# The last list of a Taylor series: blocks of eight powers with a squared matrix in place of 74 products in a row

## The diff under test

The 75 terms are split into ten blocks of eight. TensorE forms the vector's first seven further powers, `X[1]` to `X[7]`, unscaled, and between them three squarings of the matrix, up to its eighth power `MT[3]`; ScalarE copies both out of PSUM. VectorE forms each block's weighted sum, `B[j]`, by 65 multiply-adds with constants. Then nine turns go from the last block to the first: a product by the eighth power on TensorE, a multiply-add on VectorE. The segment sum now goes to bank 7; the copy into `DL` behind it is unchanged and reads bank 3.

```diff
+STEP = 8
+TAIL = TERMS - LISTS
+BLOCKS = -(-TAIL // STEP)
+    def weight(j, i):
+        w = 1.0
+        for k in range(i):
+            w *= ratios_py[LISTS + 2 + j * STEP + k]
+        return w
...
@@ tensor
-                        with pe.Fori(0, TERMS - LISTS - 1) as i:
-                            pe.wait_ge(x_r, i + 1)
-                            pe.matmul(bank[2][0:P, 0:C], MT[:, :], X[:, :], start=True, stop=True).then_inc(g_mm, 1)
-                        pe.wait_ge(x_r, TERMS - LISTS + 1)
-                        pe.matmul(bank[3][0:P, 0:C], SEG[:, :], ACC[:, :], start=True, stop=True).then_inc(sums_mm, 1)
+                        pe.wait_ge(mt_r, 1)
+                        pe.transpose(bank[4][0:P, 0:P], MT[0][:, :], ident[0:P, 0:P]).then_inc(pw_mm, 1)
+                        for i in range(1, STEP):
+                            pe.wait_ge(x_r, i)
+                            pe.matmul(bank[2][0:P, 0:C], MT[0][:, :], X[:, i - 1, :], start=True, stop=True).then_inc(x_mm, 1)
+                            if i <= 3:
+                                pe.wait_ge(pw_r, i)
+                                if i < 3:
+                                    pe.matmul(bank[6][0:P, 0:P], MT[i - 1][:, :], M[i - 1][:, :], start=True, stop=True)
+                                pe.matmul(bank[5][0:P, 0:P], M[i - 1][:, :], MT[i - 1][:, :], start=True, stop=True).then_inc(pw_mm, 1)
+                        pe.wait_ge(pw_r, 4)
+                        for i in range(BLOCKS - 1):
+                            pe.wait_ge(y_r, i + 1)
+                            pe.matmul(bank[3][0:P, 0:C], MT[3][:, :], B[:, BLOCKS - 1 - i, :], start=True, stop=True).then_inc(y_mm, 1)
+                        pe.wait_ge(y_r, BLOCKS)
+                        pe.matmul(bank[7][0:P, 0:C], SEG[:, :], B[:, 0, :], start=True, stop=True).then_inc(sums_mm, 1)
+
+                    @block.scalar
+                    def _(act):
+                        for i in range(STEP):
+                            if i < 4:
+                                act.wait_ge(pw_mm, i + 1)
+                                if i == 0:
+                                    act.activation(M[0][:, :], bank[4][0:P, 0:P], ACT.Copy).then_inc(pw_r, 1)
+                                else:
+                                    if i < 3:
+                                        act.activation(M[i][:, :], bank[6][0:P, 0:P], ACT.Copy)
+                                    act.activation(MT[i][:, :], bank[5][0:P, 0:P], ACT.Copy).then_inc(pw_r, 1)
+                            if i + 1 < STEP:
+                                act.wait_ge(x_mm, i + 1)
+                                act.activation(X[:, i + 1, :], bank[2][0:P, 0:C], ACT.Copy).then_inc(x_r, 1)
@@ vector
-                        link(dve.tensor_copy(ACC[:, :], X[:, :]))
-                        with dve.Fori(0, TERMS - LISTS - 1) as i:
-                            ch = Chain(dve, dl, i * 1 + before)
-                            dve.wait_ge(g_mm, i + 1)
-                            dve.tensor_scalar(X[:, :], bank[2][0:P, 0:C], rat[:, bass.ds(i + LISTS + 2, 1)], None, ALU.mult).then_inc(x_r, 1)
-                            dve.wait_ge(x_r, i + 2)
-                            ch.link(dve.tensor_tensor(out=ACC[:, :], in0=ACC[:, :], in1=X[:, :], op=ALU.add))
-                        dve.sem_inc(x_r, 1)
+                        dve.tensor_scalar(X[:, 0, :], G[:, 0:C], ratios_py[LISTS + 1], None, ALU.mult).then_inc(x_r, 1)
+                        done = [0] * BLOCKS
+                        for i in range(1, STEP):
+                            dve.wait_ge(x_r, i + 1)
+                            for j in range(BLOCKS - 1, -1, -1):
+                                if j * STEP + i < TAIL:
+                                    if i > 1:
+                                        ch.need(done[j])
+                                    done[j] = ch.put(dve.scalar_tensor_tensor(out=B[:, j, :], in0=X[:, i, :], scalar=weight(j, i),
+                                                                              in1=X[:, 0, :] if i == 1 else B[:, j, :], op0=ALU.mult, op1=ALU.add))
+                        ch.need(done[BLOCKS - 1])
+                        dve.sem_inc(y_r, 1)
+                        for j in range(BLOCKS - 2, -1, -1):
+                            ch.need(done[j])
+                            dve.wait_ge(y_mm, BLOCKS - 1 - j)
+                            dve.scalar_tensor_tensor(out=B[:, j, :], in0=bank[3][0:P, 0:C], scalar=weight(j, STEP), in1=B[:, j, :],
+                                                     op0=ALU.mult, op1=ALU.add).then_inc(y_r, 1)
                         dve.wait_ge(sums_mm, 1)
                         dve.tensor_copy(DL[:, :], bank[3][0:P, 0:C]).then_inc(dl_r, 1)
```

More of the change, by code:

```diff
@@ L1849, in gnn @@
                 gix, tix = sb("tl_gix", [P, 1], i32), sb("tl_tix", [P, 1], i32)
-                G, X, ACC, DL = sb("tl_g", [P, TW]), sb("tl_x", [P, C]), sb("tl_acc", [P, C]), sb("tl_dl", [P, C])
-                MT, SEG = sb("tl_mT", [P, P]), sb("tl_segT", [P, P])
+                G, DL = sb("tl_g", [P, TW]), sb("tl_dl", [P, C])
+                X, B = sb("tl_x", [P, STEP, C]), sb("tl_b", [P, BLOCKS, C])
+                MT, SEG = [sb(f"tl_mT{1 << i}", [P, P]) for i in range(4)], sb("tl_segT", [P, P])
+                M = [sb(f"tl_m{1 << i}", [P, P]) for i in range(3)]
                 endf, tf = sb("tl_end", [P, 1]), sb("tl_tf", [P, 1])
-                rows_in, ix_r, got, keys_T, x_r, g_mm, sums_mm, dl_r, added, dl = (sem(f"tl_{n}") for n in (
-                    "rows_in", "indices", "gathered", "keys_T", "x", "g_mm", "sums_mm", "rows", "added", "link"))
+                rows_in, ix_r, got, keys_T, mt_r, pw_mm, pw_r, x_mm, x_r, y_mm, y_r, sums_mm, dl_r, added, dl = (sem(f"tl_{n}") for n in (
+                    "rows_in", "indices", "gathered", "keys_T", "mT", "power_mm", "power", "x_mm", "x", "y_mm", "y", "sums_mm", "rows", "added", "link"))
                 with nc.Block() as block:
@@ L1894, in _ @@
                         dve.wait_ge(keys_T, 1)
-                        dve.tensor_scalar(MT[:, :], bank[0][0:P, 0:P], R[:, 0:1], R[:, 2:3], ALU.is_equal, ALU.mult)
+                        dve.tensor_scalar(MT[0][:, :], bank[0][0:P, 0:P], R[:, 0:1], R[:, 2:3], ALU.is_equal, ALU.mult).then_inc(mt_r, 1)
                         dve.tensor_scalar(SEG[:, :], bank[1][0:P, 0:P], R[:, 0:1], R[:, 2:3], ALU.is_equal, ALU.mult)
                         dve.wait_ge(got, 16)
-                        dve.tensor_scalar(X[:, :], G[:, 0:C], ratios_py[LISTS + 1], None, ALU.mult).then_inc(x_r, 1)
@@ L1899, in _ @@
-                        dve.wait_ge(x_r, 1)
-                        link(dve.tensor_copy(ACC[:, :], X[:, :]))
-                        before = ch.n
-                        with dve.Fori(0, TERMS - LISTS - 1) as i:
-                            ch = Chain(dve, dl, i * 1 + before)
-                            dve.wait_ge(g_mm, i + 1)
-                            dve.tensor_scalar(X[:, :], bank[2][0:P, 0:C], rat[:, bass.ds(i + LISTS + 2, 1)], None, ALU.mult).then_inc(x_r, 1)
-                            dve.wait_ge(x_r, i + 2)
-                            ch.link(dve.tensor_tensor(out=ACC[:, :], in0=ACC[:, :], in1=X[:, :], op=ALU.add))
```

## The program it belongs to

```python
def A_apply(v):
    return scale * segment_sum(edge_w[:, None] * v[edge_dst], edge_src, num_segments=n)

def substep(v, _):
    def taylor(carry, k):
        term, acc = carry
        term = A_apply(term) / k
        return ((term, acc + term), None)
    (_, acc), _ = scan(taylor, (v, v), ks)      # ks = 1..20
    return (acc, None)
out, _ = scan(substep, x, None, length=4)
```

## The kernel as it stood

| | |
|---|---|
| time, median of 3 runs | 4498.09 us (4494.44 to 4501.6) |
| profiled execution | 4499.09 us, span 4497.4 us |
| busy share of the span | PE 62%, VectorE 66%, ScalarE 22%, GpSimd 72% |
| last list, records in to the sum's scatter | 3181 to 3280 us |

### Its profile

One profiled execution on the slowest core, in us unless ns is written; L12 is line 12 of the kernel. 1 busy time (PEld: TensorE's weight loads), 2 busy tenths in 40 slices (PEclk: granted clock), 3 DMA queues, 4 the chain that ended last, 5 costly groups with the idle time before them and its releaser, 6 DMA issues. The chain is left out here.

```text
span 4497.4 us, 51000 instructions
## 1 busy us (share of the span) xinstructions
PE 2786.3 (62%) x9756; PEld 1828.6 (41%) x9756; DVE 2978.1 (66%) x6823; ACT 982.4 (22%) x2625; POOL 3258.0 (72%) x2545
## 2 busy tenths in 40 slices
PE   5734888888886576772888885321467740355554
PEld 3313555555554454552555554321344420122222
DVE  8974877777787999995899996221366640244443
ACT  0001222222222333331444442000001100122222
POOL 5777888888876777772888885777146668778877
PEclk9976878878885655555555555555555555555555
DMA  8212222222224555555444442111034432211111
GB/s 218 46 36 42 60 61 62 58 58 61 62 57 116 134 132 133 134 134 79 107 114 114 114 114 63 16 14 14 3 85 114 114 76 18 34 41 41 42 42 32
DMA packets 549660, 336.85 MB, mean 75 GB/s; under 512 B 374171, under 2 KB 490924, under 8 KB 549367
## 3 DMA queue, kind: packets, MB, share of 16 engines
q1 hardware_dynamic: 301735, 230.68, 18.3%
q0 software_dynamic: 141504, 63.14, 10.3%
q10 hardware_dynamic: 106382, 42.64, 4.1%
HBM read 188.78 MB, written 152.51 MB: 76 GB/s over the span
## 5 line engine op out<-in xcount | busy, mean ns | idle before, releaser
L717 POOL DMA_INDIRECT out_rows<-l_o,l_ixe x400 | 485.1, 1213 | 228.8 <-issue 228.8
L821 PE MATMUL banks<-place,sort_hiT 125*125 125x400 f32 x800 | 437.8, 683 | 29.9 <-DVE sort_hiT L773 29.2
L2275 PE MATMUL banks<-ident,l_h 125*64 125x125 f32 x400 | 92.4, 412 | 451.4 <-DVE l_h L221 451.4
L696 PEld LDWEIGHTS banks<-w_sb,n_z 128*125 128x125 f32 x1600 | 309.5, 299 | 134.9 <-issue 118.9
L710 POOL DMA_INDIRECT c_g<-qs_dst_by_edge,c_ixj x200 | 274.1, 1370 | 116.1 <-issue 107.5
L704 POOL DMA_INDIRECT t_g<-h_by_edge,t_ix x200 | 251.1, 1256 | 126.1 <-ACT t_ix L1481 75.8
L696 PE MATMUL banks<-w_sb,n_z 128*125 128x64 f32 x1600 | 327.2, 389 | 0.0
L360 POOL DMA_INDIRECT xq<-in_x,src_i x200 | 251.0, 1255 | 99.4 <-issue 99.4
L704 POOL DMA_INDIRECT c_words<-node_words,c_ixd x200 | 268.2, 1341 | 61.0 <-issue 61.0
L1111 POOL DMA_INDIRECT sorted_edges<-rec,c_ixp x200 | 260.4, 1302 | 69.1 <-issue 60.0
L704 POOL DMA_INDIRECT c_x<-in_x,c_ixd x200 | 260.3, 1301 | 65.3 <-issue 60.7
(11 more groups left out here) (382 smaller groups left out, 7416.6 us busy)
## 6 DMA issues: line engine op xcount, KB each, us to landing
n_x<-in_x SPq DMA_DIRECT2D x100, 224.0 KB
n_xb<-in_x SPq DMA_DIRECT2D x100, 224.0 KB
out_rows<-n_o SPq DMA_DIRECT2D x100, 224.0 KB
terms<-zeros ACTq DMA_DIRECT2D x3, 5943.4 KB
sort_src<-in_src_pad SPq DMA_DIRECT2D x50, 244.1 KB
sort_hi<-hi_by_edge SPq DMA_DIRECT2D x50, 244.1 KB
out_rows<-l_o,l_ixe POOLq DMA_INDIRECT x400, 2.8
terms<-t_tr SPq DMA_DIRECT2D x50, 127.0 KB
```

The costliest lines, as they stand in the source:

```text
L696: ins = pe.matmul(bank[7][0:P, (h * U + u) * C:(h * U + u + 1) * C], self.Z[h][:, tile_at(u)], w4_sb[:, :], start=False, stop=h * U + u == ...
L717: pool.indirect_dma_start(out=table, out_offset=bass.IndirectOffsetOnAxis(ap=ix[:, u:u + 1], axis=0), in_=rows_sb[:, u * f:(u + 1) * f], i ...
L821: ins = pe.matmul(self.sel[0:P, a, 0:HALF], lane(self.hiT[b][:, :], i), place[:, a * HALF:(a + 1) * HALF], start=True, stop=True)
L2275: ins = pe.transpose(lane(bank[4 * a + i][0:C, 0:CE], u), rU(H[a])[:, i * U + u, :], ident[0:P, 0:P])
```

## Forecast, written ahead of the run

The prediction took the two-engine ring of 74 turns, 86.3 us, to bound the stretch; 16 us until the blocks begin plus 10.5 us of turns make 26.5 us, so 4498 - 60 gives 4438 us, range 4429 to 4450 us.

## Timing with the edit

Faster: a run takes 1.5% less time than it did.

| | before | after |
|---|---|---|
| time, median | 4496.92 us (4 runs, 4494.44 to 4501.6) | 4429.24 us (4 runs, 4422.68 to 4433.61) |
| ratio, 95% interval | | 0.9845 [0.9833, 0.9858] |
| the stretch: scaling of the gathered rows to the start of the copy into `DL` | 87.80 us | 19.94 us |
| the first block's product starts | | 9.49 us into the stretch |

What follows compares the result with a forecast made beforehand.

Steps and rivals of the forecast that it cites:

- The forecast's first step: While the last list is summed, 3187 to 3273 us, the core does nothing else, so the span loses what the stretch loses.
- the powers hide under VectorE's multiply-adds: In the changed stretch, the powers with squarings between them take 11 us, hidden under VectorE's slower multiply-adds.
- the price of VectorE's 65 multiply-adds: In the changed stretch, 0.2 to 0.23 us each back to back, 13 to 15 us together; blocks begin near 16 us.
- a quicker VectorE: For the multiply-adds of the changed stretch: VectorE faster back to back would give a few microseconds.
- Nine turns ... are again 1.17 us each: 10.5 us: The blocks' turns of matmul, hand-over and one VectorE operation from PSUM cost 1.17 us each, 10.5 us together.
- Straight-line code ... could cost some microseconds more: In the changed stretch, straight-line code replacing the loop, and waits ahead of each multiply-add, could add some microseconds.
- The way to slower that the forecast held strongest: 65 multiply-adds, 16 ring turns and 5 squarings each cost 1.17 us: 100 us, ending near 4512 us; slower 0.02.

## Looking back

### Why the prediction was right in its direction and too small in its size

The main cause of the gain: the old loop was a ring of 74 products, each of which had to wait for VectorE's scaling and be waited for in turn, at 1.17 us; after the change nine turns of such a ring stand on the path, and the other work overlaps. The stretch, from the scaling of the gathered rows to the start of the copy into `DL`, fell from 87.80 to 19.94 us, which is the 67.7 us by which the median fell (4496.92 to 4429.24 us). With the 74 turns kept, but written out with constants in place of the loop and the table's column, the stretch still took 80.59 us: the count of turns, not the loop, is what was paid for. (As written, the kernel after copies bank 3 into `DL`, while its segment sum lies in bank 7: the sum's cost is in these times, its result is not in the series.)

- The forecast's first step, that what this stretch loses the whole span loses, held. Nothing else of the kernel ran beside it, and what it lost the median lost.
- That the powers hide under VectorE's multiply-adds held, but by a little only. They were put at 11 us and took 8.5 us (to 3185.71 us). The nine adds that use the seventh power began near 3186.4 us (the last of them at 3187.5 us, eight steps of 0.137 us on), so the slack was some 0.7 us; at the 11 us forecast, the powers would have set the end of adds this quick. With blocks of four, where the powers were done 3.8 us into the stretch, the first block's product still started only at 7.48 us: VectorE set it there too.
- The step that failed is the price of VectorE's 65 multiply-adds: "back to back I count 0.2 to 0.23 us, so 65 take 13 to 15 us". They started 0.137 us apart, and all 65 lay between 3178.45 and 3187.73 us, 9.3 us. The blocks began 9.5 us into the stretch, not near 16 us: 6.5 of the 8.1 us by which the stretch's gain of 67.9 us exceeded the forecast's 59.8 us (86.3 us of turns were to become 26.5 us). The forecast allowed for a quicker VectorE, but at "a few" microseconds. It took an instruction's duration in the trace, 0.224 us, for its pitch, the time from one start to the next. In the loop before no two VectorE instructions could show a pitch, since each waited for another, but ahead of the loop the same trace had some (lines below).
- With every multiply-add made to wait for the one before it, the pitch was 0.267 us, the stretch 28.73 us and the time 4438.15 us, about the 4438 us forecast. The forecast had in effect priced multiply-adds that wait for each other, and at 0.2 to 0.23 us too low even for those; that the times agree so closely is chance, in one run with a scatter of several us.
- "Nine turns ... are again 1.17 us each: 10.5 us" was also somewhat too dear. They took 9.73 us: 1.20 us for the first, whose multiply-add came behind the last of the 65, and 1.07 us for each of the other eight. With the 74 turns of the kernel before written out, a turn took 1.13 us with the table's column and 1.07 us with a constant: the constant saves 0.06 us, the missing loop 0.03 us. The last 0.8 us is outside the forecast's sum: what the stretch holds beside its turns took 1.5 us before (87.80 - 86.3) and 0.7 us after (19.94 - 9.49 - 9.73).
- "Straight-line code ... could cost some microseconds more" did not show: with the 74 turns written out a turn was shorter than in the loop, and the waits ahead of the multiply-adds left them 0.137 us apart.
- The way to slower that the forecast held strongest, each new instruction taking a whole turn (86 turns, 4512 us), did not come: the multiply-adds don't depend on TensorE one by one.

The pitch could be read from the trace of the kernel before, ahead of its loop, where VectorE instructions follow that don't need each other:

```profile
3162.31 0.21 DVE L1643 TENSOR_TENSOR k_m<-k_g,k_wr 125x64 f32<-125x64 f32 x1
3162.44 0.15 DVE L1645 TENSOR_TENSOR k_tf<-k_tf,k_endf 125x1 f32<-125x1 f32 x1
...
3182.51 0.40 DVE L1895 TENSOR_SCALAR tl_mT<-banks,tl_rec 125x125 f32<-125x125 f32 x1
3182.83 0.40 DVE L1896 TENSOR_SCALAR tl_segT<-banks,tl_rec 125x125 f32<-125x125 f32 x1
```

The 64-column instruction lasted 0.21 us and the next started 0.13 us after it; with 125 columns it was 0.40 and 0.32 us. At 0.13 us each, an estimate for 65 instructions of 64 columns is 8.5 us.

The forecast was 4438 us in a range of 4429 to 4450 us. The time lies at the very edge of it: 4429.24 us, and 0.9845 times the 4498.09 us that the forecast started from is 4428.4 us, just below.

The Trainium skill, "Vector Engine (DVE) Microarchitecture Reference", section "Measured stream behaviour on trn2", gives one- and two-source operations 1.0417 ns for each column and about 75 ns for each instruction where instructions overlap in the queue. Worked out for 64 columns that is an estimate of 142 ns; this trace agrees with 137 ns. The Trainium skill, "VectorE: DVE Perf Modes", section "The DRAIN you can't avoid", has it that a semaphore after each of eight copies cost nothing extra. No run here leaves the semaphores out: every multiply-add raises one, both at the 0.137 us and, where each also waits for the one just before, at 0.267 us. So the 0.13 us between them is the price of that wait.

### What to carry to other kernels

A chain of small products that two engines hand to each other is paid by its turns: in each, the two instructions and the two hand-overs come one after the other (1.17 us before, of which the matmul pair lasted 0.68 us and the scaling 0.28 us). Count the turns that stay on the path, and trade them for independent work, even for more of it. Price that independent work by the distance between starts in a stretch where instructions follow without waits, not by an instruction's duration; for 64 columns on VectorE here these were 0.137 and 0.219 us. Then look at which of the overlapped chains ends last, since the next step of the trade must shorten that one (here VectorE's adds, with some 0.7 us of slack on the powers).

### What the runs showed of the hardware that was not expected

- VectorE's 125x64 f32 multiply-adds started every 0.137 us while each lasted 0.219 us; a wait for the one before raised the distance to 0.267 us, though the duration was still 0.225 us.
- A scaling from PSUM by a column of a table lasted 0.284 us, by a constant 0.225 us, and the ring's turn went with it (1.13 against 1.07 us).
- A semaphore raised by VectorE's queue behind a run of multiply-adds let TensorE go 0.9 us ahead of the first block's own multiply-add (3186.72 and 3187.64 us), while the last adds of the run were still to start (the last at 3187.5 us): here the queue ran ahead of the engine.
